# Vision-transformer block with routed experts: both choices of the last token group sent in one indirect transfer, query and key weights split two groups later, unread products re-placed ahead of the experts

## The diff under test

Three edits, in seven places.

1. The last group's second choice no longer has a transfer of its own. VectorE copies the 37 rows to partitions 64 to 100 of the same column of `rowbuf` (features and logits as floats, the expert numbers as integers; the token numbers once, early), writes the second choice's destinations to the same partitions of `dest` in column 0, and GpSimd issues one transfer over 112 partitions for that group. Everybody who waited for 12 transfers waits for 11.
2. ScalarE rounds the query and key weights at its steps t = 3 and 4, after `copy_v`, in place of t = 1 and 2. VectorE splits them at g = 4 and 5 in place of 3 and 4.
3. `keep_busy` makes six products in place of seven, and one further product of 128 columns that nobody reads stands between `turn_x(0)` and the first `gate_up`.

```diff
+SECOND_AT = 64
@@ sync
-            sp.wait_ge(rows_sent, 16 * 2 * GROUPS)
+            sp.wait_ge(rows_sent, 16 * (TOPK * GROUPS - 1))
@@ tensor
-            keep_busy(7)
+            keep_busy(6)
             turn_x(0)
+            pe.matmul(bank[7][:, 0:128], w12[0][:, 0:P], w12[0][:, 0:128], start=True, stop=True)
@@ scalar
-                if t in (0, 1, 2):
-                    split_w((2, 0, 1)[t])
+                if t == 0:
+                    split_w(2)
...
                 if t >= 3:
                     copy_v(t - 3)
+                if t in (3, 4):
+                    split_w(t - 3)
...
-            act.wait_ge(rows_sent, 16 * 2 * GROUPS)
+            act.wait_ge(rows_sent, 16 * (TOPK * GROUPS - 1))
@@ vector
-                if g in (1, 3, 4):
-                    split_w((1, 3, 4).index(g))
+                if g in (1, 4, 5):
+                    split_w((1, 4, 5).index(g))
...
-            dve.tensor_copy(rowbuf[0:G_ROWS, :, TOKEN_AT], token_info[:, :])
+            then(dve.tensor_copy(rowbuf[0:G_ROWS, :, TOKEN_AT], token_info[:, :]))
+            last, R = GROUPS - 1, ROWS[GROUPS - 1]
+            dve.tensor_copy(rowbuf[SECOND_AT:SECOND_AT + R, last, TOKEN_AT:TOKEN_AT + 1], token_info[0:R, last:last + 1])
...  rank(g), behind the last instruction
+                if g == GROUPS - 1:
+                    second = rowbuf[SECOND_AT:SECOND_AT + R, g, :]
+                    dve.tensor_copy(second[:, 0:TOPI_AT], rowbuf[0:R, g, 0:TOPI_AT])
+                    dve.tensor_copy(second[:, TOPI_AT:TOPI_AT + 8].bitcast(U32), rowbuf[0:R, g, TOPI_AT:TOPI_AT + 8].bitcast(U32))
...  send(g), behind placed
+                if g == GROUPS - 1:
+                    with nc.allow_low_precision(reason="whole row numbers, one of them not zero"):
+                        dve.tensor_reduce(dest[0:R, g, 0:1], placed[0:R, 0:1, :], AX_X, ALU.add)
+                        dve.tensor_reduce(dest[SECOND_AT:SECOND_AT + R, g, 0:1], placed[0:R, 1:2, :], AX_X, ALU.add).then_inc(dest_done, 1)
+                    return
@@ gpsimd
-                n = -(-ROWS[g] // 16) * 16
+                choices = TOPK if g < GROUPS - 1 else 1
+                n = -(-G_ROWS // 16) * 16
...
-                for k in range(TOPK):
+                for k in range(choices):
```

## The program it belongs to

```
h = patches @ W_proj.T + b_proj + pos_emb              # plus a class token per image: T = 592 rows of 256
h = h + attention(layernorm(h), Wq, Wk, Wv, Wo, mem, z)  # 4 heads, causal inside an image
xf = layernorm(h) * gamma + beta
logits = xf @ router_w.T                               # 8 experts
top_v, top_i = top_k(logits, 2);  top_p = softmax(top_v)
slot[token, k] = expert * C + position in that expert  # C = 185 slots for each expert
yb[e] = (silu(xb[e] @ w12[e].T gate half) * up half) @ w3[e].T
out = h + sum over the two choices of top_p * yb[slot]
```

## The kernel as it stood

| | us |
|---|---|
| median of 3 runs (lowest, highest) | 230.68 (230.31, 230.92) |
| the profiled execution: its own time | 232.26 |
| the profiled execution: span from first to last instruction | 230.4 |
| TensorE matmul busy in that span | 211.0 (92%) |
| VectorE, ScalarE, GpSimd busy | 85.5, 75.9, 45.8 |
| mean granted TensorE clock | 0.977 |

### One profiled run, no edit

One profiled execution on the slowest core, in us unless ns is written; L12 is line 12 of the kernel. 1 busy time (PEld: TensorE's weight loads), 2 busy tenths in 40 slices (PEclk: granted clock), 3 DMA queues, 4 the chain that ended last, 5 costly groups with the idle time before them and its releaser, 6 DMA issues.

```text
span 230.4 us, 3652 instructions
## 1 busy us (share of the span) xinstructions
PE 211.0 (92%) x1349; PEld 188.3 (82%) x1349; DVE 85.5 (37%) x289; ACT 75.9 (33%) x223; POOL 45.8 (20%) x46
## 2 busy tenths in 40 slices
PE   0996989999999797999999999999999999999960
PEld 0686988767757545999999999999999999999960
DVE  7668976769867710132112111111111111111120
ACT  3435153677421500253313322222232222232310
POOL 3012300000165640000050040220220400500504
PEclk9999999999999978899999999999999999999996
DMA  6774998542023227750670860960931923200301
GB/s 226 225 238 120 293 344 291 213 193 77 23 70 98 76 60 192 231 239 0 239 312 0 311 249 3 364 215 11 410 138 46 434 87 104 91 0 0 36 1 18
DMA packets 10762, 36.17 MB, mean 157 GB/s; under 512 B 3406, under 2 KB 6816, under 8 KB 8568
## 3 DMA queue, kind: packets, MB, share of 16 engines
q1 hardware_dynamic: 7894, 32.88, 39.7%
q0 software_dynamic: 2336, 2.13, 4.9%
q10 hardware_dynamic: 514, 0.92, 1.2%
HBM read 31.42 MB, written 5.35 MB: 160 GB/s over the span
## 4 chain that ended last, share of the span: by engine, by line
PE 79%; DVE 7%; DMA 4%; POOL 3%; issue 3%; ACT 1%; POOLq 1%; ACTq 0%
PE bank L614 36%; PE bank L626 17%; PE bank L596 3%; PE bank L519 2%; DMA wp_sb<-in 2%; PE bank L506 2%; PE bank L392 2%; POOL token_rows L1178 2%; PE bank L475 1%; DVE x_lo L913 1%; PE bank L639 1%; PE bank L461 1%; PE bank L487 1%; DMA rows_in<-token_rows 1%; PE bank L435 1%
## 5 line engine op out<-in xcount | busy, mean ns | idle before, releaser
L614 PE MATMUL bank<-xb,w 128*128 128x185 f32 x512 | 93.1, 326 | 0.7 <-DVE xb L1117 0.7
L614 PEld LDWEIGHTS bank<-xb,w 128*128 128x128 f32 x512 | 83.5, 193 | 1.2 <-issue 0.8
L1141 DVE TENSOR_TENSOR hid<-bank,sg 128x185 f32<-128x185 f32 x64 | 22.4, 351 | 107.6 <-ACT sg L834 107.6
L834 ACT ACTIVATE sg<-bank 128x185 f32<-128x185 f32 x64 | 20.9, 327 | 91.2 <-PE bank L614 91.2
L626 PE MATMUL bank<-hid,w 128*128 128x185 f32 x256 | 50.2, 319 | 0.0
L1195 POOL DMA_INDIRECT out<-yw,slot_token x16 | 23.9, 1495 | 119.8 <-ACT yw L854 110.5
L626 PEld LDWEIGHTS bank<-hid,w 128*128 128x128 f32 x256 | 42.1, 189 | 0.0
L1178 POOL DMA_INDIRECT token_rows<-rowbuf,dest x12 | 11.6, 965 | 6.2 <-DVE dest L1086 3.2
L356 PE MATMUL bank<-wp_hi,x_hi 128*111 128x256 f32 x36 | 11.5, 320 | 0.5 <-DVE x_lo L913 0.5
L357 PE MATMUL bank<-wp_lo,x_hi 128*111 128x256 f32 x36 | 10.6, 296 | 0.0
L358 PE MATMUL bank<-wp_hi,x_lo 128*111 128x256 f32 x36 | 10.6, 295 | 0.0
(11 more groups left out here) (150 smaller groups left out, 250.8 us busy)
## 6 DMA issues: line engine op xcount, KB each, us to landing
w<-in SPq DMA_DIRECT2D x8, 2048.0 KB, 10.2
w<-in SPq DMA_DIRECT2D x8, 1024.0 KB, 4.9
x_flat<-in SPq DMA_DIRECT2D x6, 333.0 KB, 5.5
token_rows<-rows_in SPq DMA_DIRECT2D x1, 1728.0 KB
rows_in<-token_rows SPq DMA_DIRECT2D x8, 144.0 KB
wp_sb<-in ACTq DMA_DIRECT2D x2, 384.0 KB, 5.2
out<-h SPq DMA_DIRECT2D x5, 111.0 KB
w_sb<-in SPq DMA_DIRECT2D x2, 256.0 KB, 5.9
```

What stands on the lines that cost most here:

```text
L614: mm = pe.matmul(o, w[:, part, k, :], xb[b][:, k, :], start=(k == 0), stop=(k == KD - 1))
L834: act.activation(sg[:, step % 2, :], bank[GU_BANK[step % len(GU_BANK)]][:, 0:NS], ACT.Silu).then_inc(silu_done, 1)
L1141: dve.tensor_tensor(hid[:, step % 4, :], bank[GU_BANK[step % len(GU_BANK)]][:, NS:2 * NS], sg[:, step % 2, :], ALU.mult).then_inc(hid_done, 1)
```

## Measured

Change in run time: -0.73%.

The changed kernel takes 229.18 us in the median of five executions (228.70 to 229.34); the kernel before, in the same comparison, 230.92 (230.31 to 232.08). The ratio is 0.9927 with a 95% interval of 0.9901 to 0.9953: faster, by 0.73%. The forecast of faster and the range of 228.4 to 231.3 held; the point, 230.2, was 1.0 us too high.

What follows compares the result with a forecast made beforehand. TensorE's chain bounds the kernel, with the first expert product waiting on GpSimd's six back-to-back sends. Terms -1.19 + 0.38 + 0.17 + 0 + 0.20 + 0 = -0.44 us gave 230.24 from 230.68; range 228.4 to 231.3.

Steps and rivals of the forecast that it cites:

- first rival: TensorE's clock no longer falls when the experts start: worth -1.8 us, giving 228.5; chance 0.2.
- The last send: GpSimd's queue: the last transfer starts where the fifth did, at 82.00 in place of 83.19, -1.19 us.
- The landing: The merged last transfer over 112 partitions lands later after its start than the small one: +0.38 us, bounds 0 and +0.43.
- The copies on GpSimd: VectorE's new copies lengthen GpSimd's first send of group 4: +0.17 us, bounds 0 and the copy's whole 0.41.
- VectorE's extra work: Copies and a second reduction delay the last group's destinations by at most 0.46 us, hidden behind queued sends: 0.
- The splits: Moved query and key splits in the first stage: values of group 3 change by +0.20 us, bounds -0.32 and +0.60.
- third rival: The merged transfer lands like a small one, copies and splits cost nothing: -1.19 us, giving 229.5; chance 0.18.
- the clock as it was: The summed forecast assumed TensorE's clock still falls to half level at the experts' start; chance 0.3, covering 229.9 to 230.5.
- sign named as speaking against it: Observation that would show the forecast wrong: TensorE at full clock through the experts' start.
- second rival: TensorE's clock falls in executions where it had not: price +1.8 us, giving 232.0, or 231.1 at half; chance 0.22.
- My argument against that rival: TensorE pauses 0.89 us ahead of the transposes and 0.42 behind them: 1.31 in place of 1.28.
- The seventh product: Removing one unread TensorE product gains nothing on the path, up to 0.38 us if the send lands like a small one.

Runs made afterwards that it cites:

- e9: Changed kernel whose last transfer still covers 112 partitions but writes only the first choice's 37 rows; one execution, 229.37 us.
- e2: Kernel before with only the second edit, query and key weights rounded and split later; ratio 1.0003 to the kernel before.
- e6: Changed kernel with the query and key splits back in their old places; ratio 0.9946 to the kernel before.
- e1: Kernel before with only the first edit, one transfer for the last group; ratio 0.9946 to the kernel before.
- e3: Kernel before with only the third edit, six unread products and the small one; ratio 1.0006 to the kernel before.
- e4: Changed kernel without the small 128-column product behind the transposes; ratio 0.9977 to the kernel before.
- e5: Changed kernel with seven unread products and no small one, so the first two edits; ratio 0.9937 to the kernel before.
- e11: Changed kernel with five unread products in place of six, small one kept; ratio 0.9987 to the kernel before.
- e7: Changed kernel with seven unread products in place of six, small one kept; ratio 0.9957 to the kernel before.

## Looking back

### Why the prediction was right, and where it was off

**In short.** The forecast had the right place, GpSimd's queue of sends, and a quarter of the size: 0.44 us, where 1.74 was measured. The range held because it reached down to the price of the first rival, a kept clock (228.5).

**The last send: right.** Forecast -1.19. The start moved by 1.51, of which 0.31 was there at the first send of the queue already (76.66, in place of 76.97): -1.20.

**The landing: sized too high.** Forecast +0.38, measured 2.41 - 2.17 = +0.24. The step took the new transfer to be like the large ones because its partitions are spread like theirs; e9 (2.3) beside the changed kernel (2.41) suggests that the number of written rows counts too.

**The copies on GpSimd: wrong, nothing in place of +0.17.** The 0.29 us copy at 79.23 and the small one at 79.44 lie wholly inside the send that starts at 79.19, which took 0.94 us like the three others behind the first. By the Trainium skill, "SBUF — State Buffer", section "SBUF: two separate sides", GpSimd could not write that send's descriptors during such a copy, and the send would wait. This trace shows no such wait: the send had started 0.04 us ahead of the copy, and neither its 0.94 us nor its landing (2.6 us) is longer than its neighbours'. The row that I took for the price (1.15 us beside a VectorE instruction) was the first send of all, and no run here says what made it long.

**VectorE's extra work: hidden, as forecast.** The destinations end at 80.12 and were 79.96 + 0.16 before; with the execution's lead of 0.3 that is 0.3 later (at most 0.46 forecast), and GpSimd's queue kept its spacing.

**The splits: sized too high.** Forecast +0.20; the values of group 3 start at 29.50, in place of 29.80, and 0.36 of lead was there before: +0.06 (e2: +0.08). The mechanism was as told: 1/sqrt took 0.55 us in group 3 and 0.93 in group 5, and the split pushed `hnT_lo` behind it. The two lengths agree once more with the section "Who interferes with whom" of the same page of the Trainium skill. But h of the last group came 0.89 - 0.36 = 0.53 earlier, not 0.32 to 0.38, and that paid for nearly all of the 0.60. In time, e2 and e6 show neither gain nor loss.

**The sum of these terms** is -1.20 + 0.24 + 0 + 0 + 0.06 = -0.90, in place of -0.44; the read-back added -0.11 (2.80 us from landing to transposes, in place of 2.91). e1's lower executions, with the sends alone, have -0.96. So the third rival, the send as the whole of it, was nearer than the forecast for the copies and the splits, but not for the landing.

**The clock: the step that failed.** The forecast kept "the clock as it was". The sign named as speaking against it, a full clock through the experts' start, is what the profile shows: the first rival, at 0.2, came true in part. It is worth 1.67 us in the profiled pair (1.77 by the prediction), but only where before had the fall. The doubt raised under the second rival was sound: 52 of 74 executions of before lie some 1.5 us below the others, and the profiled one was of the dear kind. Taking the clusters for the fall, as the profiled executions bear out (232.26 of before, e3 and e4 above, with the fall; e2 below, without), the rival's -1.77 holds for about 30% of executions: 10/31 of 1.52 us, -0.49 on average in the first batch. With the 229.32 of the changed kernel against 230.36, -1.04, that makes -1.53, or 0.66%, inside the measured interval of 0.47 to 0.99%.

My argument against that rival counted the pauses at 0.89 + 0.42 us; they are 0.42 + 0.24. The six products ended where the forecast had them (79.36 + 7.11 = 86.47; 86.74 less the lead of 0.3). But the rows came 0.42 sooner than the sum had them, by 0.14 of landing, 0.17 of copies and 0.11 of read-back, and the two records of the small product fill 0.49 us, not 0.22. So the terms that were sized too high also hid the clock's gain.

**The seventh product: "gains nothing" holds only in part.** e5, with seven and no small one, has a typical execution (229.53) 0.2 us above the changed kernel's. There are two ways to lose. Where the stretch ahead of the experts is too empty the clock can fall there, 1.5 to 1.7 us (before, e3, e4; e11's upper half by its times). And seven products can end after the rows, above all where the half level lasts long (to 85.2 and 84.9 in the profiles of e1 and e2; to 83.3 in e7's, which loses less). The mean granted clocks of the timed executions fit this: the nine late ones of e1, e5 and e7 (230.14 to 230.62) have 0.976 or 0.977, all their others 0.981 to 0.985. Six and the small one avoid most of both: none of twelve executions is in an upper cluster, and with a half level to 85.0 e6's six are over at 87.48, where e1's seven took until 88.60. That holds only with the early rows: e3 has the same products and gains nothing. Nor do the medians show what the third edit adds: e1 and e5, without it, have ratios of 0.9946 and 0.9937, with intervals that overlap the changed kernel's. The second rival's fall did not come about, yet e4 shows that without the small product it would have, in half of the executions, which takes most of the gain (0.9977).

The Trainium skill ("TensorE: Matmul & The Clock Gate", section "Part 4: PE-mode transpose") would have the small product count where transposes do not. e4 against the changed kernel agrees that it matters; no run separates its work from the pause that it fills, and e3 and e11 show that it is not enough.

**Left open.** Why the half level begins and ends at other times in each execution; what 36 of the 52 lower executions of before did, whose mean clocks of 0.980 to 0.991 lie above both the profiled fall and e2's long half level (0.977 each): they seem to have kept the clock with the products and rows of before, and none of them was profiled; whether every timed execution of an upper cluster has the fall, since only one in each run was profiled (the 22 of before have mean clocks of 0.977 to 0.979, but so have some of its lower ones, as e2's profiled execution with its long half level); and whether e6's two of eleven, against none of twelve, mean that the splits' order shifts the clock.

### What to carry to other kernels

Look at the single executions behind a median before you price a stall of the clock from one profile: here it was present in three of ten, and its price counts only so often. Unread products ahead of a wait can fail on either side, too few and the clock can fall behind them, too many and they can end after the data; size them again whenever the data's arrival moves, and fill short waits behind it too. A queue of back-to-back indirect sends pays a full issue for each, so merging two small ones saves one issue less what the larger landing costs, as long as the landing is what ends last.

### What the runs showed of the hardware that was not expected

- In the last sends of the queue the landing grew with both partitions and written rows: 2.2 us (48 partitions, 37 rows), 2.3 (112, 37), 2.41 (112, 74), 2.5 to 2.6 (112, 111). Earlier large sends took up to 4.2. The issue on GpSimd followed the partitions, 0.885 us for 48 and 0.94 for 112, with 37 rows written or 74.
- A float32 copy of 37x264 on VectorE inside an indirect send cost the send nothing (0.94 us), while a split with two float32 operands lengthened GpSimd's 1/sqrt from 0.55 to 0.93 us.
- The same program has executions some 1.5 us apart, and the profiled ones above differ in whether the granted clock is at 1.00 or falls to 0.50 for 3.4 us around the experts' start (24 records in 4.01 us, or in 5.50 to 5.68). The half level during the unread products ended anywhere from 82.2 (e3) to 85.2 (e1).
